# Block 0's K and Q placed directly into SBUF rows, 16 heads in 48 rows over three slots, and mask and FFN weights prepared inside block 0

### What does this kernel compute?

```python
x = x + xattn0(ctx, ctx, layernorm(x))              # softmax(q k^T / sqrt(128)) v, then Wo and bo
x = x + ffn0(layernorm(x))                          # in the kernel: layernorm, gamma, beta
x = x + xattn1(layernorm(x), ctx, ctx, mask)        # scores / sqrt(8), -inf where mask == 0
x = x + ffn1(layernorm(x))                          # 8 bit activations x ternary weights, conv of 3 taps, silu
```

### What does the change do?

Block 0's K and Q parts are no longer written to scratch and read back. Six DMAs each copy one part straight to the eight rows of each product, K's issued by SyncE, Q's by ScalarE. All 16 heads of K and Q now stand in rows 0 to 47 with two rows for the maximum behind them, where before heads 0 to 7 stood in rows 0 to 47 and heads 8 to 15 in rows 64 to 111. Three slots are used in turn, where before there were two for each layer. The -1 and 0 rows are set by memsets on DVE and POOL and no longer by DMAs. The placing of a unit's maxima is one DMA instead of two. Block 1's preparation starts 2 steps later. The loads of the mask and of the FFN weights, and their conversion on DVE, move from ahead of the first scores to steps -1 to 15. The mask for the second pass is kept once and broadcast.

```diff
+SLOTS = 3
+K_PRODUCTS = ((0, 3, 5), (1, 4), (2,))
+Q_PRODUCTS = ((0, 1, 2), (3, 4), (5,))
-    add(-26, "clear", 0, 0)
-    add(-26, "clear", 1, 0)
+    for piece in range(CLEARS):                       # CLEARS = 7
+        add(-13, "clear", 1, piece)
+        add(1 + piece, "clear", 2, piece)
+    add(20, "clear", 4, 0)
-        s = PER_BLOCK * k - (26 if k == 1 else 28)
-        old = AT_BLOCK.get((layer, b - 2))
+        s = PER_BLOCK * k - (24 if k == 1 else 28)
+        old = k - SLOTS if k >= SLOTS else None
-        add(s + 3, "write_k", k, 0)
+        add(s + 3, "write_k" if k else "place_k", k, 0)
-            add(s + 4, "write_q", k, 0)
+            add(s + 4, "write_q" if k else "place_q", k, 0)
...
-    add(-20.5, "load_rest", 0, 0)
-    add(-20, "mask", 0, 0)
-    add(-19, "weight_mean", 0, 0)
-    add(-18, "quant_w", 0, 0)
+    for n, step in enumerate((-5, -4.5, -1, 1, 3, 4)):
+        add(step, "load_rest", 0, n)
+    add(9, "mask", 0, 0)
+    add(10, "mask", 0, 1)
+    add(11, "sum_w", 0, 0)
+    add(12, "sum_w", 0, 1)
+    add(13, "weight_mean", 0, 0)
+    add(14, "quant_w", 0, 0)
+    add(15, "quant_w", 0, 1)
...
+                    elif kind == "place_k":
+                        sp.wait_ge(slot_set[0], 2)
+                        wait_emptied(sp, ("proj_k", k, 0))
+                        wait_emptied(sp, ("proj_k", k, 1))
+                        for part, products in enumerate(K_PRODUCTS):
...
+                            for p in products:
+                                sp.dma_start(kst[0][DH * p:DH * p + DH, :, :], k_parts[:, part, :]).then_inc(kq_read[0], 16)
...
-                        for part in range(2):
-                            row = 64 * (HG * j // 8) + 6 * DH + part
-                            sp.dma_start(qst[layer][b % 2][row:row + 1, HG * j:HG * j + HG, :],
-                                         max_rows[k % 2][HG * part:HG * part + HG, :]).then_inc(max_placed[k % 2], 16)
+                        sp.dma_start(qst[k // NJ % SLOTS][PARTS:PARTS + 2, HG * j:HG * j + HG, :], max_rows[k % 2][:, :]).then_inc(max_placed[k % 2], 16)
...
+                    elif kind == "place_q":
+                        act.wait_ge(slot_set[0], 2)
+                        wait_emptied(act, ("proj_q", k, 0))
+                        for part, products in enumerate(Q_PRODUCTS):
+                            if part:
+                                act.wait_ge(q_split, part)
+                            for p in products:
+                                act.dma_start(qst[0][DH * p:DH * p + DH, :, :], q_parts[:, part, :]).then_inc(kq_read[0], 16)
...
-            link(nc.vector.memset(vst[0][0][:, :, :, :].rearrange("p t h d -> p (t h d)"), 0.0))
-            nc.vector.memset(vst[0][0][:, :, :, DH:DH + 1], 1.0).then_inc(v_set[0][0], 1)
+            nc.vector.memset(kst[0][:, :, :].rearrange("p h c -> p (h c)").bitcast(f32), MINUS_ONES).then_inc(slot_set[0], 1)
...
-                        for i in range(2):
-                            nc.vector.tensor_scalar(mask_exp[:, :, i, :], maskT_i[:, :, :], 0.0, MASK_EXP, ALU.is_equal, ALU.mult).then_inc(mask_set, 1)
+                        dve.wait_ge(mask_in[1], 16)
+                        nc.vector.tensor_scalar(mask_exp[:, :, 0, :], maskT_i[:, :, :], 0.0, MASK_EXP, ALU.is_equal, ALU.mult).then_inc(mask_set, 1)
```

More of the change, by code:

```diff
@@ L3 @@
 from contextlib import ExitStack
+import struct
 B, S, D = 4, 256, 128
@@ L16 @@
 MASK_MAX, MASK_EXP = -1e30, -3e38
+PARTS = 6 * DH
+MINUS_ONES = struct.unpack("<f", b"\x80\xbf\x80\xbf")[0]
 BLOCKS = [(0, 0), (0, 1), (0, 2), (1, 0), (0, 3), (1, 1), (1, 2), (1, 3)]
@@ L27 @@
 STEPS = UNITS * KT
+SLOTS = 3
+K_PRODUCTS = ((0, 3, 5), (1, 4), (2,))
+Q_PRODUCTS = ((0, 1, 2), (3, 4), (5,))
+KQ_READ = [192 if k == 0 else 64 if k < SLOTS else 80 for k in range(NB)]
 LEAD = 24
+CLEARS = 7
 PER_BLOCK = NJ * KT
@@ L62, in schedule @@
             add(s + 3.5, "split_q", k, 0)
-            add(s + 4, "write_q", k, 0)
[L64 to L69, removed]
+            add(s + 4, "write_q" if k else "place_q", k, 0)
+            add(s + 4 if k else -6, "add_bo", k, 0)
+        add(max(s + 5, free + 1) if k else -10, "proj_v", k, 0)
+        add(max(s + 6, free + 2) if k else -9, "proj_v", k, 1)
+        if k:
+            add(max(s + 6, free), "read_k", k, 0)
+            if layer == 0:
+                add(max(s + 7, free), "read_q", k, 0)
         e = PER_BLOCK * (k + 1)
@@ L78, in schedule @@
             k1 = AT_BLOCK[(1, b)]
-            old = AT_BLOCK.get((1, b - 2))
+            old = k1 - SLOTS if k1 >= SLOTS else None
             free = PER_BLOCK * (old + 1) if old is not None else -99
@@ L180, in build @@
         ones = sb("ones", [128, 128])
-        minus16 = sb("minus16", [128, 512], bf16)
-        zeros16 = sb("zeros16", [128, 256], bf16)
+        zeros16 = sb("zeros16", [2 * H, S], bf16)
         neghalf = sb("neghalf", [128, QT])
         round_bias = sb("round_bias", [128, 2])
-        kst = [[sb(f"kst{l}{i}", [128, H // 2, SK], bf16) for i in range(2)] for l in range(2)]
-        qst = [[sb(f"qst{l}{i}", [128, H, S], bf16) for i in range(2)] for l in range(2)]
-        vst = [[sb(f"vst{l}{i}", [128, KT, H, 32]) for i in range(2)] for l in range(2)]
+        kst = [sb(f"kst{i}", [128, H, SK], bf16) for i in range(SLOTS)]
+        qst = [sb(f"qst{i}", [128, H, S], bf16) for i in range(SLOTS)]
+        vst = [sb(f"vst{i}", [128, KT, H, 32]) for i in range(SLOTS)]
         mask_max = sb("mask_max", [128, QT, SK])
-        mask_exp = sb("mask_exp", [128, KT, 2, S], bf16)
+        mask_exp = sb("mask_exp", [128, KT, 1, S], bf16)
         masked = sb("masked", [128, 2, SK], bf16)
@@ L258, in build @@
         small_in = sem("small_in")
-        mask_in = sem("mask_in")
-        ffn_in = sem("ffn_in")
+        mask_in = [sem(f"mask_in{i}") for i in range(2)]
+        ffn_in = [sem(f"ffn_in{i}") for i in range(2)]
         k_written, q_written = sem("k_written"), sem("q_written")
@@ L264, in build @@
         stored = sem("stored")
[L266 to L270, removed]
+        id_set, ones_set, zeros16_set, hid_set = (
+            sem(n) for n in ("id_set", "ones_set", "zeros16_set", "hid_set"))
+        slot_set = [sem(f"slot_set{i}") for i in range(SLOTS)]
+        round_set = sem("round_set")
+        v_set = [sem(f"v_set{i}") for i in range(SLOTS)]
         sm_filled, max_taken = sem("sm_filled"), sem("max_taken")
@@ L281, in wait_emptied @@
             eng.wait_ge(emptied[JOB[task] % 2], JOB[task] // 2 + 1)
+        k_halved = [sem(f"k_halved{i}") for i in range(2)]
         k_split, q_split = sem("k_split"), sem("q_split")
@@ L322, in _ @@
             sp.dma_start(ctx_sb[:, 0:1, :], ctxT[0:1].rearrange("b d k -> d b k")).then_inc(ctx_in[0], 16)
[L323 to L335, removed]
-            sp.dma_start(proj[:, 2:8, :], projT[:, 2:8, :]).then_inc(proj_in[1], 16)
[L337 to L341, removed]
+            sp.wait_ge(ctx_in[0], 16)
+            sp.dma_start(proj[:, 2:8, :], projT[:, 2:8, :]).then_inc(proj_in[1], 16)
             for half in range(FIRST, LAST + 1):
@@ L351, in _ @@
                         sp.dma_start(conv_sb[:, :, :], conv.rearrange("(c p) n -> p c n", p=128)).then_inc(small_in, 16)
[L352 to L357, removed]
+                    elif kind == "load_rest":
+                        if t == 0:
+                            sp.dma_start(ctx_sb[:, 2:B, :], ctxT[2:B].rearrange("b d k -> d b k")).then_inc(ctx_in[2], 16)
+                        elif t == 1:
+                            sp.dma_start(res[:, 2:B, :, :].rearrange("p b t d -> p (b t) d"),
+                                         x[2:B].rearrange("b (t p) d -> p (b t) d", p=128)).then_inc(x_in[2], 16)
+                        elif t == 2:
+                            sp.dma_start(mask_i[:, :, :], mask.rearrange("(t p) k -> p t k", p=128)).then_inc(mask_in[0], 16)
+                        elif t == 3:
+                            sp.dma_start(maskT_i[:, :, :], maskT.rearrange("(t p) q -> p t q", p=128)).then_inc(mask_in[1], 16)
+                        elif t == 4:
+                            sp.dma_start(w1_sb[:, :], w1T).then_inc(ffn_in[0], 16)
+                        else:
+                            sp.dma_start(w2_sb[:, :, :], w2T.rearrange("(c p) n -> p c n", p=128)).then_inc(ffn_in[1], 16)
+                    elif kind == "place_k":
[3 more added lines that the diff above has]
+                        for part, products in enumerate(K_PRODUCTS):
+                            if part == 1:
+                                for half_done in k_halved:
+                                    sp.wait_ge(half_done, 1)
+                            elif part == 2:
+                                sp.wait_ge(k_split, 2)
+                            for p in products:
+                                sp.dma_start(kst[0][DH * p:DH * p + DH, :, :], k_parts[:, part, :]).then_inc(kq_read[0], 16)
@@ L370, in _ @@
```

(94 more changed lines are left out.)

31 lines of the change are left out of this document (6 added, 25 removed).

### What did one profiled run look like?

The page is one execution under the profiler, slowest core; times in us unless marked ns, Lnnn a source line. Parts: engine busy times, 40 slices in busy tenths (PEclk is TensorE's granted clock), DMA queues, the critical chain, the costliest instruction groups (busy, mean ns, idle before and its releaser), DMA issues.

```text
span 363.0 us, 6935 instructions
## 1 busy us (share of the span) xinstructions
PE 301.5 (83%) x2328; PEld 147.7 (41%) x2370; DVE 264.8 (73%) x688; ACT 211.2 (58%) x457; POOL 99.8 (28%) x215
## 2 busy tenths in 40 slices
PE   2418699997999999999998978999999888988442
PEld 1303344353445544544453434544454434434231
DVE  3869677876777996686789697787658887643673
ACT  2202267665676677465666758475555866686543
POOL 8936206102621673043405000063301000100100
PEclk9999899999999999999999999999999999999755
DMA  7999941271242084115041500020450000000000
GB/s 214 244 215 120 275 70 67 68 121 27 89 87 90 3 218 103 45 48 128 3 103 56 122 0 2 16 90 0 102 91 0 3 0 3 15 3 2 0 13 16
DMA packets 24402, 26.08 MB, mean 72 GB/s; under 512 B 2864, under 2 KB 21680, under 8 KB 23600
## 3 DMA queue, kind: packets, MB, share of 16 engines
q1 hardware_dynamic: 24096, 25.51, 30.7%
q10 hardware_dynamic: 272, 0.13, 0.1%
HBM read 13.44 MB, written 9.96 MB: 64 GB/s over the span
## 4 chain that ended last, share of the span: by engine, by line
PE 60%; DVE 12%; ACT 9%; issue 7%; DMA 7%; SPq 2%; POOL 2%; another core or an unknown queue 0%; DVEq 0%; ACTq 0%
PE st L799 14%; PE pv L831 14%; PE sm L816 10%; PE st L796 7%; DMA qst<-q_scratch 4%; ACT probs L504 4%; DVE masked L623 3%; PE side L848 2%; DVE row_max L620 2%; PE side L860 1%; DMA ctx_sb<-ctxT 1%; PE side L876 1%; PE side L881 1%; PE side L917 1%; PE side L856 1%
## 5 line engine op out<-in xcount | busy, mean ns | idle before, releaser
L504 ACT ACTIVATE probs<-st 128x512 f32<-128x512 f32 x256 | 138.8, 591 | 8.6 <-PE st L799 8.2
L623 DVE CUSTOM_DVE_ANT_0 masked<-sm,mask_max 128x512 bf16<-128x512 f32 x128 | 86.5, 688 | 32.0 <-PE sm L816 24.7
L620 DVE TENSOR_REDUCE row_max<-sm 128x1 f32<-128x512 f32 x128 | 84.6, 687 | 32.9 <-PE sm L816 27.9
L799 PE MATMUL st<-qst,kst 128*128 128x256 bf16 x512 | 99.5, 276 | 8.9 <-ACT probs L504 3.8
L816 PE MATMUL sm<-kst,qst 128*128 128x512 bf16 x231 | 90.4, 392 | 10.7 <-DMA qst<-q_scratch 6.2
L831 PE MATMUL pv<-probs,vst 128*32 128x256 f32 x1024 | 81.8, 391 | 1.0
L799 PEld LDWEIGHTS st<-qst,kst 128*128 128x128 bf16 x512 | 42.7, 98 | 60.7 <-ACT probs L504 18.4
L796 PE MATMUL st<-mask_exp,id 128*128 128x512 bf16 x111 | 42.7, 385 | 3.2 <-ACT probs L504 2.7
L471 POOL CAST max_parts<-row_max 128x8 bf16<-128x8 f32 x32 | 6.4, 201 | 123.2 <-DVE row_max L623 89.9
L816 PEld LDWEIGHTS sm<-kst,qst 128*128 128x128 bf16 x256 | 25.1, 99 | 23.1 <-DVE row_max L620 9.2
L831 PEld LDWEIGHTS pv<-probs,vst 128*32 128x32 f32 x1024 | 20.1, 108 | 32.7 <-issue 22.4
(11 more groups left out here) (119 smaller groups left out, 348.1 us busy)
## 6 DMA issues: line engine op xcount, KB each, us to landing
kst<-k_scratch SPq DMA_DIRECT2D x16, 384.0 KB, 5.6
k_scratch<-k_parts SPq DMA_DIRECT2D x8, 384.0 KB, 2.7
qst<-q_scratch SPq DMA_DIRECT2D x16, 192.0 KB, 5.3
k_scratch<-k_parts SPq DMA_DIRECT2D x8, 256.0 KB, 3.0
q_scratch<-q_parts SPq DMA_DIRECT2D x8, 192.0 KB, 2.2
kst<-minus SPq DMA_DIRECT2D x8, 128.0 KB, 9.0
qst<-zeros SPq DMA_DIRECT2D x16, 64.0 KB, 6.6
k_scratch<-k_parts SPq DMA_DIRECT2D x8, 128.0 KB, 2.8
```

The lines of the kernel that those rows point to most:

```text
L504: nc.scalar.activation(probs[step % NP][:, 2 * odd:2 * odd + 2, :], st[half % NST][:, :, :], ACT.Exp, scale=SCALES[layer]).then_inc(exp_do ...
L620: nc.vector.tensor_reduce(m_out, sm[count % 2][:, :], X, ALU.max).then_inc(max_taken, 1)
L623: nc.vector.tensor_tensor_reduce(masked[:, n % 2, :], sm[count % 2][:, :], mask_max[:, n // HG, :], 1.0, MASK_EXP, ALU.add, ALU.max, m_out ...
L799: ins = nc.tensor.matmul(st[n % NST][:, g, :], ks[:, h % 8, 128 * kt:128 * kt + 128], qs[:, h, :], start=layer == 0, stop=layer == 0 or g ...
```

### What were the times without the change?

| what | value |
|---|---|
| time, median of 3 runs | 364.7 us |
| the profiled execution: span | 363.0 us |
| PE busy | 301.5 us, 83% |
| DVE busy | 264.8 us, 73% |
| ACT busy | 211.2 us, 58% |
| POOL busy | 99.8 us, 28% |
| one row maximum on DVE (L620), from `sm` | 0.687 us |
| one PE matmul of `sm` (L816), mean | 0.392 us |
| DMA, 0 to 45 us | 9.63 MB |

### What was predicted before the run?

The prediction took the change to act on the lead-in: 364.7 before, minus 6.8 for the earlier second pass, plus 3.5 for VectorE work stalling TensorE, gives 361.4 us. It predicted 361.3 us, range 356 to 366.

### Did it help?

The edit cost 3.1% of the run time.

The changed kernel takes 375.83 us (median of 4 runs, 375.49 to 376.52) against 364.25 us for the kernel before on the same chip (median of 4, 362.68 to 365.25): a ratio of 1.031, with a 95% interval of 1.027 to 1.036. It is 11.6 us slower.

A forecast was written before the change was run, and what follows sets the result against it.

The forecast's parts named there:

- A landing of about 3 us puts the first score near 21.5 us: Lead-in: without scratch, six Q copies at 0.67 us issue end near 18.5 us; first score near 21.5 instead of 25.6.
- 22 scores later the second pass starts; about 15 us: Before the second pass: 22 scores, each paced by a 0.687 us row maximum, take 15.1 us; it starts near 37 us.
- The placing of the first maxima is no longer last: Second pass start: block 1's splits now stand behind the first maxima, so their 3.6 us placing no longer holds it last.
- The conversions inside block 0 give back some 3.5 us: Block 0's scores: 7 us of mask and weights work meets about 3.5 us idle VectorE; the remainder, 3.5 us, stalls TensorE.
- The steady blocks count nothing: Blocks after the lead-in: they keep their matmuls, so no gain or loss was counted there.
- The way to a slower time: Block 1's late K and Q cost 5 us, VectorE gives back 7: 369.9, half gives 366; slower by over 0.5% chance 0.15.

### Why was the prediction wrong?

The main cause of the 11.6 us: the change copies block 0's K and Q in twelve DMAs that each write 8 neighbouring rows of SBUF, and while such copies of K ran alone they moved only 59 GB/s. The last of Q's copies landed 15.43 us after its issue and the first score started at 31.47 us. With the same copies sent to rows that are not neighbours, the landing took 4.89 us, the first score started at 21.31 us and the kernel took 365.68 us instead of 375.83: 10.2 us from this alone. That is also most of the miss of 14.5 us against the forecast of 361.3. The rest, 4.4 us, is in the main a second loss behind the start of the second pass, which ate what the earlier start had gained.

The stretches between exponentials show both, and show that the rest of the kernel does not move (us, from the traces):

| exponentials | before | changed | changed, rows apart | changed, block 0 through scratch | changed, no conversions |
|---|---|---|---|---|---|
| start of the first | 44.4 | 49.5 | 39.1 | 43.1 | 50.1 |
| 1 to 17 | 17.3 | 22.7 | 22.7 | 22.7 | 21.5 |
| 17 to 41 | 20.9 | 23.0 | 23.1 | 23.0 | 21.9 |
| 41 to 49 | 10.1 | 8.2 | 8.2 | 8.2 | 8.2 |
| 49 to 145 | 103.7 | 103.6 | 103.7 | 103.7 | 103.7 |
| 145 to 161 | 23.2 | 24.2 | 23.2 | 24.2 | 24.1 |
| 161 to 256 | 112.3 | 112.3 | 112.3 | 112.3 | 112.3 |

Point by point:

- **"A landing of about 3 us puts the first score near 21.5 us."** This is the step that failed. The prediction gives no row for the 3 us. In the page of the kernel before, the writes of the parts to scratch in HBM land in 2.2 to 3.0 us, but the reads into 48 rows of SBUF take 5.3 to 5.6 us, and the nearest relatives, copies from SBUF into 16 neighbouring rows, take still longer (KB each, median us to landing):

```profile
kst<-minus SPq DMA_DIRECT2D x8, 128.0 KB, 9.0
qst<-zeros SPq DMA_DIRECT2D x16, 64.0 KB, 6.6
```

  They stood among other transfers, so this is a hint and no price. Measured: 15.43 us, and 31.47 us for the first score. The six issues ended at 16.6 us, sooner than the 18.5 forecast. The whole K, 768 KB, moved from 8.8 to 21.8 us, some 60 GB/s, and Q's packets started only at 22.9 us, behind the last of K's, although they were issued from 12.07 us on by another engine. The bytes and not only the number of issues should have been priced: 1,152 KB through copies of 8 rows. With rows apart the first score came at 21.31 us, close to the forecast, but by luck: the landing of 4.89 us was longer than 3, and the last issue sooner than forecast by as much.
- **"22 scores later the second pass starts; about 15 us."** It started 17.6 us behind the first score (49.07 against 31.47), so 2.5 us were missing. Projections stand between the scores.
- **"The placing of the first maxima is no longer last."** True for the first unit and missed for the second. Its maxima were issued at 51.90 us behind block 1's read of K, landed 6.90 us later, and TensorE waited 3.9 us. Before, this placing went out at 44.2 us and TensorE waited 0.5 us for it. Block 1's K parts now go out 3.3 us ahead of the second pass (45.81 against 49.07), where before it was 8.0 us (35.78 against 43.74), so K's write and read, those of Q and the maxima want one queue in the same stretch. The price of this is 5.4 us between the exponentials 1 and 17, the same with neighbouring rows, with rows apart and with block 0 sent through scratch.
- **The clock was in no term.** Of these 5.4 us the wait itself makes some 3.4 us. In the 8 exponentials behind it, 9 to 17, another 2.9 us are lost (12.7 against 9.8 us), while the clock of TensorE stood at 0.50 until 64.7 us. The chain of waits has the same instructions in both states:

```profile
60.89 0.54 PE st L843 x2
61.43 0.43 PE sm L857
...
69.50 0.32 PE st L843 x2
69.82 0.22 PE sm L857
```

  The clock fell at 57.9 us, while TensorE waited for the maxima (55.0 to 58.8 us), and rose at 64.7 us. In the kernel before it was low for 3.4 us (43.2 to 46.6) and not for 6.8. The split into 3.4 and 2.9 us, less 0.8 us that the kernel before lost to its own low clock between the exponentials 1 and 5, is an estimate from these starts; no run kept the wait and took away the low clock.
- **"The conversions inside block 0 give back some 3.5 us."** Too large. With constants in their place the kernel took 373.94 us, 1.9 us less, and in the stretch where they stand, exponentials 17 to 41, it took 1.1 us less. The other part lies ahead of them, where the clock was low for 3.4 us less.
- **"The steady blocks count nothing."** Held from exponential 49 to 145, and from 161 to the end, although the reads into the new 48 rows land more slowly in the medians of the page (K 6.9 us against 5.6, Q 6.7 against 5.3). Between 145 and 161, of the eight traces four have a stretch of 3.4 us at clock 0.50 (the changed kernel's is one), and these take 24.1 to 24.2 us where the other four take 23.2: this is the last us of the changed kernel's lag. What set it off is not shown.
- **The way to a slower time** named block 1's K and Q arriving late. Something near it happened, but it was the smaller portion, and moving block 1 two steps earlier brought nothing (366.22 us against 365.68, both with the rows apart).

What stays open is the exact make-up of the second portion. Putting the maxima ahead of block 1's reads gave 377.97 us: block 1's scores then waited 7.8 us for Q, whose read stood behind a load of the mask as well. With the rows apart, issuing 768 KB of other loads some 3 us sooner took 1.3 us off the wait for the maxima (4.4 to 3.1); the time, 364.83 us, cannot be told from that without it. Whether the rest comes from the reads into 48 rows instead of rows 0 to 47 and 64 to 111 was not tried; in the traces the second half of block 1's K read landed in 8.0 to 8.3 us instead of 6.3. The second portion also swallows the good start: with the rows apart the first score came 4.3 us ahead of the kernel before (21.31 us against 25.6), and by exponential 17 nothing of it was left (61.8 us against 61.6).

### What carries over to other kernels?

Price a DMA by the rows of SBUF that it writes as well as by its bytes: copies into 8 neighbouring partitions moved 59 GB/s, and the same copies into rows two and four apart 142 GB/s. Where the order of rows is free, as in a contraction, spread them. When a start is brought forward, look at the next thing that the consumer waits for and at what stands ahead of it in the same queue: the gain can be spent there. A wait of TensorE can cost more than its length: look at the granted clock behind it.

### What did the runs show of the hardware?

- 8 neighbouring destination partitions: 59 GB/s and 162 ns for a packet of 1,024 bytes. 8 partitions apart (every fourth, or every second): 142 GB/s and 53 ns. By the Trainium skill, DMA: Bandwidth & Descriptors, section Why a DMA increments its semaphore by 16 and not by 1, a copy runs on the largest number of engines up to 16 that divides the outer sizes of both sides, here 8 for 8 rows and 128; 1,024 bytes in 53 ns on 8 engines is 155 GB/s, an estimate, and the trace has 142 GB/s in 10 to 12 us with packets on 50.4% of 16 engines, which agrees.
- Copies issued by ScalarE from 12.07 us on had their first data packet at 22.9 us, just behind the last packet of the K copies that SyncE had issued (21.8 us). With rows apart it was the same order, 16.1 behind 15.8, and with the loads moved as well 15.6 against 16.0, an overlap of 0.4 us. A second issuing engine did not make these transfers run side by side.
- The granted clock fell to 0.50 during a wait of TensorE for a DMA and stayed there for some us of work: changed kernel 57.9 to 64.7 us (wait of 3.9 us until 58.8), rows apart 47.2 to 54.1 (4.4 us until 48.9), maxima ahead of the reads 59.5 to 69.8 (7.8 us until 65.0). It also fell with no such wait: in the changed kernel from 225.1 to 228.6 us, behind a wait of 0.8 us for VectorE. Two `st` matmuls took 0.54 us at 0.50 and 0.32 us at 1.00.
